# A transformer block with causal squared attention and four experts: rotary steps split by 128-token tile, and new engine orders

## The edit

The sine product, the rotary sum, the rounded half, the rest and the copy of the rest are each done for one 128-token tile at a time with a semaphore count per tile, and each tile's DMA transpose is awaited and issued by itself. The ScalarE copy of the rest, two instructions over both tiles before, is one instruction per tile with both k inside; `stack` becomes flat with a small pad for that. VectorE's two-tile steps (`input_norm`, `output_norm`, the first step of `router_logits`, the last of `router_weights`) take the tile as an argument and are placed singly. The order of steps in `batch` is new on VectorE, ScalarE, GpSimd and TensorE.

```diff
@@ -161,7 +161,9 @@
         rope_qk = sb("rope_qk", [128, NT * 2 * D])
         rope1 = sb("rope1", [128, NT * 2 * D])
         rope2 = sb("rope2", [128, NT * 2 * D])
-        stack = sb("stack", [128, NT, 2, HEADS, SLOTS, DH], F16)
+        SLOT = SLOTS * DH
+        TILE = 2 * HEADS * SLOT
+        stack = sb("stack", [128, NT * TILE + 4 * DH], F16)
         NV = NT * EXPERTS
         scrap = sb("scrap", [128, NV, D])
         NR = NV + NT + 4 * NT
@@ -265,13 +267,13 @@
         s_v = signal("s_v", 1)
         s_qk_sq = signal("s_qk_sq", 1)
         s_ms = signal("s_ms", 3)
-        s_rope_qk = signal("s_rope_qk", 1)
+        s_rope_qk = signal("s_rope_qk", NT)
         s_r2_wide = signal("s_r2_wide", 1)
         s_rope1 = signal("s_rope1", NT)
-        s_rope2 = signal("s_rope2", 1)
-        s_high = signal("s_high", 1)
-        s_low = signal("s_low", 1)
-        s_stack = signal("s_stack", 1)
+        s_rope2 = signal("s_rope2", NT)
+        s_high = signal("s_high", NT)
+        s_low = signal("s_low", NT)
+        s_stack = signal("s_stack", NT)
         stack_turned = [signal(f"stack_turned{p}", NT * 16 // 2) for p in range(2)]
         s_gram = signal("s_gram", NT)
         s_var = signal("s_var", NV)
@@ -385,16 +387,14 @@
                     sp.dma_start(xe[p][D - 1:D, :, :].bitcast(F32),
                                  std_t[p][k * EXPERTS:(k + 1) * EXPERTS, :].bitcast(F32)).then_inc(std_placed[p].sem, 16)
 
-            def turn_stacks(n, p):
-                sp.wait_ge(s_stack.sem, s_stack.at(n, 1))
+            def turn_stacks(n, p, t):
+                sp.wait_ge(s_stack.sem, s_stack.at(n, t + 1))
                 sp.nop(nofuse=True)
-                if s_scores.due(n - 2, NG):
+                if t == 0 and s_scores.due(n - 2, NG):
                     sp.wait_ge(s_scores.sem, s_scores.at(n - 2, NG))
                     sp.nop(nofuse=True)
-                for t in range(NT):
-                    sp.dma_start(qk_t[p][:, :, t * 128:(t + 1) * 128],
-                                 stack[:, t].rearrange("p k h s d -> p (k h s d)"),
-                                 transpose=True).then_inc(stack_turned[p].sem, 16)
+                sp.dma_start(qk_t[p][:, :, t * 128:(t + 1) * 128], stack[:, t * TILE:(t + 1) * TILE],
+                             transpose=True).then_inc(stack_turned[p].sem, 16)
 
             def batch(j, p):
                 n, q = j + 1, 1 - p
@@ -408,7 +408,8 @@
                         sp.nop(nofuse=True)
                     sp.dma_start(x_in[q][:], x_v[:, bass.ds((n + 2) * NT, NT), :]).then_inc(x_loaded[q].sem, 16)
                 if exists(n):
-                    turn_stacks(n, q)
+                    turn_stacks(n, q, 0)
+                    turn_stacks(n, q, 1)
                 if exists(j - 1):
                     sp.wait_ge(s_y.sem, s_y.at(j - 1, 1))
                     sp.nop(nofuse=True)
...
@@ -631,17 +631,22 @@
                         dve.wait_ge(s_r2_wide.sem, s_r2_wide.at(n - 1, 1))
                     v.reciprocal(r2[:].rearrange("p t k h -> p (t k h)"), ms_eps[:]).then_inc(s_ms.sem, 1)
 
-            def rope_sum(n):
-                dve.wait_ge(s_rope1.sem, s_rope1.at(n, NT))
-                dve.wait_ge(s_rope2.sem, s_rope2.at(n, 1))
-                v.tensor_tensor(rope_qk[:], rope1[:], rope2[:], ALU.add).then_inc(s_rope_qk.sem, 1)
-
-            def stack_low(n):
-
-                dve.wait_ge(s_high.sem, s_high.at(n, 1))
-                high_low = stack[:].rearrange("p t k h s d -> p (t k h) s d")
-                v.tensor_tensor(high_low[:, :, 1, :], rope_qk[:].rearrange("p (h d) -> p h d", d=DH),
-                                high_low[:, :, 0, :], ALU.subtract).then_inc(s_low.sem, 1)
+            def rope_sum(n, t):
+                dve.wait_ge(s_rope1.sem, s_rope1.at(n, t + 1))
+                dve.wait_ge(s_rope2.sem, s_rope2.at(n, t + 1))
+                tile = slice(t * 2 * D, (t + 1) * 2 * D)
+                v.tensor_tensor(rope_qk[:, tile], rope1[:, tile], rope2[:, tile], ALU.add).then_inc(s_rope_qk.sem, 1)
+
+            def slots_of(t):
+
+                return stack[:, t * TILE:(t + 1) * TILE].rearrange("p (kh s d) -> p kh s d", s=SLOTS, d=DH)
+
+            def stack_low(n, t):
+
+                dve.wait_ge(s_high.sem, s_high.at(n, t + 1))
+                v.tensor_tensor(slots_of(t)[:, :, 1, :],
+                                rope_qk[:, t * 2 * D:(t + 1) * 2 * D].rearrange("p (h d) -> p h d", d=DH),
+                                slots_of(t)[:, :, 0, :], ALU.subtract).then_inc(s_low.sem, 1)
 
             def x_twice_low(n, p):
 
...
@@ -802,47 +805,52 @@
                     dve.nop(nofuse=True)
                     v.bn_aggr(pair(p, F_AT, t), stats[:, t, :]).then_inc(s_mean_var_f.sem, 1)
 
-            def output_norm(j, p):
+            def output_norm(j, p, t):
                 dve.wait_ge(s_root2.sem, s_root2.at(j + 3, 3))
                 if s_y.due(j - 1, 1):
                     dve.wait_ge(s_y.sem, s_y.at(j - 1, 1))
-                for t in range(NT):
-                    v.scalar_tensor_tensor(ffn_n[:, t, :], acc[p][:, t, :],
-                                           root2[:, F_AT + 2 * t + 1:F_AT + 2 * t + 2], on_g_all[:],
-                                           ALU.mult, ALU.mult).then_inc(s_ffn_n.sem, 1)
+                v.scalar_tensor_tensor(ffn_n[:, t, :], acc[p][:, t, :],
+                                       root2[:, F_AT + 2 * t + 1:F_AT + 2 * t + 2], on_g_all[:],
+                                       ALU.mult, ALU.mult).then_inc(s_ffn_n.sem, 1)
 
             def batch(j, p):
                 h, n, m, q = j - 1, j + 1, j + 2, 1 - p
                 has_h, has_j, has_n, has_m = exists(h), exists(j), exists(n), exists(m)
                 if has_j:
+                    std_columns(j, 1)
                     router_rank(j, 1)
-                    std_columns(j, 1)
+                if has_h:
+                    scale_z(h, q)
+                if has_j:
                     router_logits(j, 2)
                     router_rank(j, 2)
-                if has_h:
-                    scale_z(h, q)
+                if has_n:
+                    xt_low(n, q)
                 if has_j:
                     router_rank(j, 3)
-                if has_n:
-                    xt_low(n, q)
-                    x_twice_low(n, q)
+                if has_m:
+                    input_stats(m, p)
                 if has_h:
                     combine(h, q, 2, 0)
                     combine(h, q, 2, 1)
                 if has_n:
                     rope_cos(n, 0)
+                    rope_cos(n, 1)
                 if has_j:
                     router_weights(j, p, 0)
                 if has_n:
-                    rope_cos(n, 1)
-                if has_m:
-                    input_stats(m, p)
-                if has_n:
-                    router_var(n, q, 1)
+                    x_twice_low(n, q)
                 if has_j:
                     gate_total(j)
+                    router_weights(j, p, 1)
                 if has_m:
                     input_moments(m, p)
+                if has_n:
+                    router_var(n, q, 1)
+                if has_j:
+                    router_weights(j, p, 2)
+                if has_n:
+                    rope_sum(n, 0)
                 if known(j) and j == -1:
                     setup_gram()
                 if has_n:
@@ -850,53 +858,59 @@
                 if has_h:
                     combine(h, q, 3, 0)
                     combine(h, q, 3, 1)
-                if has_n:
-                    rope_sum(n)
+                    add_attention(h, q)
+                if has_n:
+                    stack_low(n, 0)
+                    rope_sum(n, 1)
                 if has_h:
                     output_stats(h, q)
-                    add_attention(h, q)
-                if has_j:
-                    router_weights(j, p, 1)
                 if has_n:
                     variances(n, q, 1)
                 if has_h:
                     output_moments(h, q)
+                if has_j:
+                    router_weights(j, p, 3)
                 root2_input(m, q, has_n, has_m, has_h)
                 if has_n:
-                    stack_low(n)
-                if has_j:
-                    router_weights(j, p, 2)
-                if has_n:
                     mean_squares(n, 0)
+                if has_j:
+                    router_weights(j, p, 4, 0)
+                if has_n:
+                    stack_low(n, 1)
                 newton2(m, 0)
                 if has_j:
-                    router_weights(j, p, 3)
+                    router_weights(j, p, 4, 1)
                 newton2(m, 1)
-                if has_j:
-                    router_weights(j, p, 4)
+                if has_n:
+                    mean_squares(n, 1)
                 newton2(m, 2)
                 if has_j:
                     combine(j, p, 0, 0)
                     combine(j, p, 0, 1)
```

(194 more changed lines are left out.)

1 line of the change is left out of this document (removed).

## What the kernel has to compute

```python
x = L0_attn_x
xn = _layernorm(x, axis=-1)
x = x + attn(xn) + ffn(xn)

def attn(x):
    q = rope(rmsnorm(x @ Wq.T + bq, norm_w))      # per head of 8
    k = rope(rmsnorm(x @ Wk.T + bk, norm_w))
    v = x @ Wv.T + bv
    pattern = square(einsum('bqhd,bkhd->bhqk', q, k) / 8) * causal
    z = einsum('bhqk,bkhd->bqhd', pattern, v)
    return x + z @ Wo.T

def ffn(h):
    g = softmax(layer_norm(h, rn_g, rn_b) @ router_w.T)
    top2_w, top2_idx = top_k(g, 2)                # weights then made to sum to 1
    hid = relu(layer_norm(einsum('bsd,edh->bseh', h, w1), ln_g, ln_b))
    expert_out = einsum('bseh,ehd->bsed', hid, w2)
    return layer_norm(sum of the two chosen experts * top2_w, on_g, on_b)
```

## The kernel as it stood

| | |
|---|---|
| time, median of 3 runs | 564.02 us (563.6 to 564.79) |
| time of the profiled execution | 564.2 us |
| span of the profiled execution | 562.5 us |
| mean granted TensorE clock | 0.996 of full speed |
| busy: PE, PEld, DVE | 91%, 69%, 87% of the span |
| busy: ACT, POOL | 78%, 53% of the span |
| chain that ended last | DVE 37%, PE 23%, issue 23%, ACT 6%, POOL 6% |

### Its profile

One profiled execution on the slowest core, in us unless ns is written; L12 is line 12 of the kernel. 1 busy time (PEld: TensorE's weight loads), 2 busy tenths in 40 slices (PEclk: granted clock), 3 DMA queues, 4 the chain that ended last, 5 costly groups with the idle time before them and its releaser, 6 DMA issues.

```text
span 562.5 us, 19267 instructions
## 1 busy us (share of the span) xinstructions
PE 512.5 (91%) x5582; PEld 388.6 (69%) x5582; DVE 490.9 (87%) x2336; ACT 437.5 (78%) x973; POOL 298.4 (53%) x426
## 2 busy tenths in 40 slices
PE   5618999999999999999999999999999999999994
PEld 2605777777777777777777777777777777677773
DVE  5576899999999999999999999999999999999863
ACT  0237888888898888888888888888988888889861
POOL 1124555555665555555655555556565555556541
PEclk9999999999999999999999999999999999999998
DMA  3152554455434443444334434444344434443320
GB/s 92 32 132 86 121 129 107 85 132 124 128 107 121 122 107 99 113 122 131 112 112 122 131 79 108 127 125 126 102 128 122 112 75 131 121 131 102 106 49 19
DMA packets 122641, 60.92 MB, mean 108 GB/s; under 512 B 70764, under 2 KB 122614, under 8 KB 122616
## 3 DMA queue, kind: packets, MB, share of 16 engines
q1 hardware_dynamic: 122616, 60.63, 40.5%
HBM read 5.82 MB, written 4.19 MB: 18 GB/s over the span
## 4 chain that ended last, share of the span: by engine, by line
DVE 37%; PE 23%; issue 23%; ACT 6%; POOL 6%; DMA 1%; DVEq 1%; POOLq 0%; ACTq 0%; SPq 0%
DVE scrap L660 7%; PE ps_o L1340 4%; DVE xn L586 4%; DVE gate_den L750 3%; ACT hid_t L1010 3%; POOL rope L1101 3%; POOL probs L1093 3%; DVE r L632 2%; PE ps_h L1249 2%; PE ps_a L1278 2%; ACT probs L1003 2%; DVE stats L797 2%; DVE scale_e L756 2%; PE ps_o L1349 2%; PE ps_a L1270 2%
## 5 line engine op out<-in xcount | busy, mean ns | idle before, releaser
L1093 POOL TENSOR_SCALAR_AFFINE_SELECT probs<-probs 128x512 f32<-128x512 f32 x256 | 181.8, 715 | 104.1 <-ACT probs L1003 97.6
L1003 ACT ACTIVATE probs<-ps_s 128x768 f32<-128x768 f32 x256 | 194.6, 798 | 2.5 <-PE ps_s L1295 2.5
L1340 PE MATMUL ps_o<-w_sb,hid_t 128*128 128x128 f32 x1024 | 141.8, 281 | 0.0
L1340 PEld LDWEIGHTS ps_o<-w_sb,hid_t 128*128 128x128 f32 x1024 | 126.9, 191 | 14.2 <-issue 11.4
L1311 PE MATMUL ps_z<-probs,vz 128*32 128x256 f32 (+1 forms) x2048 | 109.8, 332 | 0.0
L1311 PEld LDWEIGHTS ps_z<-probs,vz 128*32 128x32 f32 x2048 | 53.4, 109 | 47.1 <-POOL probs L1093 14.4
L1234 PE MATMUL ps_h<-xe_h,w_h 128*128 128x256 f32 x256 | 85.1, 332 | 0.0
L778 DVE SCALAR_TENSOR_TENSOR acc<-ps_o,scale_e,acc 128x128 f32<-128x128 f32 x192 | 58.1, 343 | 24.9 <-PE ps_o L1340 23.3
L1010 ACT ACTIVATE hid_t<-ps_h 128x512 f32<-128x512 f32 x128 | 75.1, 587 | 4.4 <-PE ps_h L1236 2.7
L1236 PE MATMUL ps_h<-xe_h,w_l 128*128 128x256 f32 x256 | 72.2, 282 | 0.0
L1235 PE MATMUL ps_h<-xe_l,w_h 128*128 128x256 f32 x256 | 71.6, 280 | 0.0
(11 more groups left out here) (161 smaller groups left out, 1027.8 us busy)
## 6 DMA issues: line engine op xcount, KB each, us to landing
xe_h<-xt_h SPq DMA_DIRECT2D x32, 512.0 KB, 3.4
xe_l<-xt_l SPq DMA_DIRECT2D x32, 512.0 KB, 4.1
x_in<-in_L_attn_x SPq DMA_DIRECT2D x32, 128.0 KB, 2.2
out<-y SPq DMA_DIRECT2D x32, 128.0 KB, 1.9
qk_t<-stack SPq DMA_TRANSPOSE x64, 3.2
w_raw<-in_L_ffn_w SPq DMA_DIRECT2D x1, 512.0 KB, 4.0
w_sb<-in_L_ffn_w SPq DMA_DIRECT2D x1, 512.0 KB, 3.8
xe_h<-std_t SPq DMA_DIRECT2D x32, 4.0 KB
```

Of the source, the lines that this page charges most:

```text
L1003: a.activation(probs[g % 2][:, heads, :], ps_s[:, heads, 0:3 * 128], ACT.Square, scale=1.0 / DH).then_inc(s_probs.sem, 1)
L1093: g_.affine_select(out=diagonal, in_=diagonal, compare_op=ALU.is_ge, fill=0.0, base=0, pattern=[[0, 2], [0, 2], [1, 128]], channel_multipl ...
L1340: last = t_.matmul(ps_o[:, t * D:(t + 1) * D], hid_t[e % 2][:, at:at + 128], w2_sb[:, e * CH + c, :], start=(c == 0), stop=(c == CH - 1))
```

## Forecast, written ahead of the run

The prediction took PE and DVE to share the bound, handing work over once a batch at its end. It summed 0.4 - 0.12 = 0.28 us a batch, 9 us over 31 batches, to 555 us; range 546 to 566 us.

## Measured

New time over old: 0.9842, so faster.

The changed kernel takes 555.41 us against 564.13 us, a ratio of 0.9842 (95% interval 0.9823 to 0.986): 8.7 us or 0.28 us a batch over 31 batches.

What follows compares the result with a forecast made beforehand.

Steps and rivals of the forecast that it cites:

- r comes 1 us earlier: On DVE at the batch's end, r ahead of the second xn step, router logits and std: about 1 us earlier.
- The earlier ReLU gives PE 0.4 of 0.67 us a batch back: At the batch's end, ACT's last ReLU starts when its matmuls end, saving 0.4 us of PE's 0.67 us wait.
- the std columns: On DVE, putting these first should start PE's std transposes slightly earlier; no size given.
- its strongest way to the other side: DVE is the real bound, the ReLU gap only moves, 0.23 us is paid 31 times: 571 us; slower: chance 0.20.
- The split costs 0.23 us a batch, half of it charged: On DVE, halved rope_qk and stack steps cost 0.23 us a batch; idle time absorbs some, about half charged.
- The earlier start of the stack's DMA brings little: The stack's DMA is not awaited on time-critical ground, so starting it earlier brings little; no size given.
- the right sum, 0.28 us a batch: Whole batch: 0.4 us gained at PE's ReLU wait less 0.12 us charged for the split.

## Looking back

### Why the time was right and its reasons only in part

The kernel went from 564.13 to 555.41 us, and 555 us had been predicted. The main cause is the place of one DVE step, the reciprocal r, ahead of the normalising steps `xn`: GpSimd's mask of the last head group, which had held ms_eps (the step before r) and `xn`, then runs beside r, which it does not hold. With r and ms_eps alone moved early, the old kernel took 550.48 us instead of 563.92; with r alone put back late, the changed kernel took 566.10 us. Why that place counts is not what the prediction said.

**r comes 1 us earlier: right.** In the timelines r starts 1.61 us ahead of the transposes of the next x before the change (313.41 and 315.02 us) and 2.66 us ahead after it (307.00 and 309.66 us). ACT's wait for r, 1.18 us a batch, is gone.

**The earlier ReLU gives PE 0.4 of 0.67 us a batch back: the wait fell, but the time did not hang on it.** The 0.67 us was the wait of PE's weight loads; the matmuls waited 0.41 us, and that wait is gone. But with the ReLU simply put ahead of the widening of r in the old kernel it went, too, and the time stayed, 563.77 against 564.32 us: the matmuls then waited for DVE's std columns, which PE transposes next, 0.67 instead of 0.19 us a batch. Two paths from DVE, one by r and the ReLU, one by the std columns, came to PE within 0.2 us of each other. Shortening one gains nothing; what shortens DVE's own string of work shortens both. The prediction had named the std columns, but put no price on them, and the time hung on their path. So the case that it had named as its strongest way to the other side, DVE as the real bound and the gap only moved, described the old kernel, and the change was faster all the same, since DVE's string became shorter, which that case had not allowed for.

**What r's place does to DVE: this was missing.** Before, GpSimd's mask of the last head group ran just while DVE came to ms_eps and `xn`, and held them. In the timeline of the kernel before (start, us, engine and line) ms_eps takes 0.62 us in one batch, where the mask starts first, and 0.22 us in the next, where the mask starts behind it; there two `xn` take 1.32 us:

```profile
295.60 1.34 POOL L1093 TENSOR_SCALAR_AFFINE_SELECT probs<-probs 128x512 f32<-128x512 f32 x2 [1.26 <-ACT probs L1003]
295.69 0.62 DVE L624 SCALAR_TENSOR_TENSOR ms_eps<-ms_sum,eps_s 128x64 f32<-128x64 f32 x1
...
311.69 0.22 DVE L624 SCALAR_TENSOR_TENSOR ms_eps<-ms_sum,eps_s 128x64 f32<-128x64 f32 x1
311.73 1.34 POOL L1093 TENSOR_SCALAR_AFFINE_SELECT probs<-probs 128x512 f32<-128x512 f32 x2 [1.36 <-ACT probs L1003]
311.82 1.32 DVE L586 TENSOR_SCALAR xn<-x_in,var,root 128x128 f32<-128x128 f32 x2
```

With r and ms_eps alone moved ahead, the mask runs beside r instead, which takes its usual 0.54 us, and two `xn` take 0.93 us:

```profile
304.14 1.34 POOL L1094 TENSOR_SCALAR_AFFINE_SELECT probs<-probs 128x512 f32<-128x512 f32 x2 [1.35 <-ACT probs L1004]
304.17 0.54 DVE L632 RECIPROCAL r<-ms_eps 128x64 f32<-128x64 f32 x1
...
304.63 0.93 DVE L586 TENSOR_SCALAR xn<-x_in,var,root 128x128 f32<-128x128 f32 x2
```

With that mask cut to four columns, which leaves the last head group unmasked, and no step moved, `xn` fell from 0.63 to 0.34 us, ms_eps from 0.42 to 0.22 us, and the kernel to 543.36 us. So the mask's hold on DVE cost the old kernel up to 21 us, and the early r alone gave 13.4 us. In three runs the period moved nearly as `xn` and ms_eps did: by 0.44 us a batch for 0.47 us with r and ms_eps early, by 0.70 us for 0.77 us with the short mask, by 0.40 us for 0.45 us with r put back late in the changed kernel. The Trainium skill, page "SBUF — State Buffer", section "Who interferes with whom", states such a lock: a DVE instruction with two SBUF inputs contends with a GpSimd instruction that reads SBUF, and so does one in a two-port mode, which `tensor_scalar` can enter; whichever issues first has the shared ports for its whole length, and the other fully blocks. The trace agrees for `xn` and ms_eps, with the numbers above.

**The split costs 0.23 us a batch, half of it charged: mis-sized.** Alone, in the old orders, it cost 17.8 us, 0.57 us a batch, where the halves were held by GpSimd, too (0.63 us for 256 columns against 0.41 us for a free step of that width). In the new orders half a `rope_qk` even takes 0.91 us and other steps grew as well (one ffn_n from 336 to 435 ns, var from 138 to 456 ns), yet DVE's busy time rose by only 0.17 us a batch, since `xn`, ms_eps and two small router steps (gate_den, chosen) were set free. And the part of it that PE waits for became shorter: from the `combine` of expert 2 to the std columns DVE takes 13.3 us instead of 13.6 us, as the statistics of a later input (0.47 us) now run ahead of that `combine`, in the stretch in which PE works towards it. This is read from the timelines; that move was not tried alone. That 555 us came out is luck: the right sum, 0.28 us a batch, came from a gain put down to the wrong wait and a cost charged at a fifth of what it was by itself (0.12 against 0.57 us).

**The earlier start of the stack's DMA brings little: right for the waits, wrong for the orders.** PE hardly waits for the transposes before or after (0.5 us in all from 200 to 480 us after). But with the new orders and the rotary path joined again over both tiles, its weight loads waited 0.38 us a batch for them and the kernel took 568.40 us. The split does not pay by itself (581.69 us in the old orders); it is what lets the new orders fit, as far as one placing of the joined steps can show.

**Where the rest went.** r and ms_eps moved alone give 13.4 us, the whole change 8.7 us, so all the rest, beside that, cost 4.7 us. In the changed kernel PE holds 66% of the chain and stands idle only 0.22 us a batch ((300 - 295.85)/300 x 15.65) at a period of 15.65 us, though with the short mask and the old orders the period was 15.26 us. One piece of those 0.4 us stands in the trace, a wait of PE for DVE's first `combine`, 0.18 us a batch:

```profile
PE ps_o L1359 <- DVE acc L774: 3.2, 9, 0.4
```

The split alone in the old orders has that wait, too (4.3 us in 17 waits), and the kernel before, the one with r and ms_eps early and the one with the short mask have none. Where the rest of the 0.4 us goes was not tried. Also open is how much of the early r's gain would remain if the ReLU still stood behind a late r, as each run that set `xn` free also brought r earlier.

### What to carry to other kernels

Before a wait is counted as a gain, look for the second row of waits just behind it on the same engine: where two paths end within 0.2 us, taking one away only renames the wait. A step of unusual length for its width (here 590 ns for two columns, 147 ns elsewhere) may be a wait in disguise; see which instruction of GpSimd runs beside it, and put there a step that isn't held. Price a split of DVE steps by the place where the halves will stand, not by the column count alone.

### What the hardware showed unexpectedly

A held DVE step shows as busy, not idle. In the changed kernel both sums of the rotary halves end 0.28 us after the GpSimd instruction beside them (299.63 and 299.91 us; 302.53 and 302.81 us):

```profile
298.90 0.73 POOL L1119 TENSOR_TENSOR rope<-qkv,sin_t 128x256 f32<-128x256 f32 x1
299.05 0.86 DVE L638 TENSOR_TENSOR rope_qk<-rope 128x256 f32<-128x256 f32 x1
...
301.75 0.78 POOL L1140 TENSOR_TENSOR base<-x_in,xn 128x256 f32<-128x256 f32 x1 [0.76 <-DVE base L794]
301.86 0.95 DVE L638 TENSOR_TENSOR rope_qk<-rope 128x256 f32<-128x256 f32 x1
```

The reciprocal r, which reads one SBUF tensor, kept its time wherever it stood: 0.54 to 0.55 us in all eight kernels, beside a mask or not. `xn`, which reads one tensor and two single columns, did not (0.63 us beside the mask, 0.34 us with the short one). The Trainium skill, page "SBUF — State Buffer", section "Who interferes with whom", says that a DVE instruction with at most one SBUF input, outside the two-port modes, does not contend with GpSimd; r bears this out.
